# Far rows split by columns in the own part, and the order of V, xl and the products changed

### What is the reference?

```python
HW = einsum('bnf,fo->bno', x, W)
A_norm = relu((adj + adj.T) * 0.5)
D = sum(A_norm, axis=1)
d = where(D > 0, D ** -0.5, 0)
L = eye(N) - d[:, None] * A_norm * d[None, :]
y = layernorm(x + relu(einsum('nm,bmo->bno', L, HW)), axis=-1)   # no scale or shift, eps 1e-5
```

### Which lines change?

The relu of far_sum into S_hi and S_lo is taken by columns in the own part (one piece of 12 x 128 columns per own step on ScalarE and on VectorE) instead of by rows in the far part. ScalarE still takes the row sums of far_sum in the far part, now with its output in own_sum, and three rows ahead. All far_sum additions are on VectorE; GpSimd's quarter goes there. V is added from the rows before their relu, by an instruction that takes the relu itself. xl, V and the degree are reordered on VectorE. TensorE multiplies both xh products of a tile before it waits for xl, and takes the column sums at the places of a table. Epilogue and last two tiles are as before but for the order of their three products.

```diff
 ORING = 3
-AHEAD = 2
+AHEAD = 3
 X_PROMPT = 8
 X_LATE = 13
-LATE = 12
+DVE_LATE = 9
+DVE_LAG = 12
+ACT_LATE = 12
 LAST = 2
+COLUMNS = {(3, 1): [5], (4, 4): [6], (5, 4): [7], (6, 4): [8], (7, 4): [9], (8, 1): [10], (9, 0): [11], (10, 0): [12], (11, 0): [13], (11, 3): [14], (11, 4): [15]}
 def shell_parts(k, T, OWN):
...
         far_added = sem("far_added")
-        far_added_pool = sem("far_added_pool")
         own_copied = sem("own_copied")
         far_summed = sem("far_summed")
+        own_done = sem("own_done")
         hi_done = sem("hi_done")
+        sum_done = sem("sum_done")
         lo_done = sem("lo_done")
...
-                        sp.wait_ge(far_added, (FB - 1) * (old + 1))
-                        sp.wait_ge(far_added_pool, old + 1)
-                    elif old < T - 2:
+                        sp.wait_ge(far_added, FB * (old + 1))
+                    else:
                         sp.wait_ge(v_ready, old - OWN + 1)
+                        sp.wait_ge(relu_done, old - OWN + 1)
                 start = places[k]
...
                     inverse_root(k - 1)
-                if k < OWN:
-                    pool.wait_ge(shell_in[k][1], 16)
-                    i, j = (FB - 1) * GT, T - GT
-                    pool.tensor_tensor(far_sum[:, i:i + GT, cols(k)], by_tile(tiles(k, j, k, False, GT)),
-                                       by_tile(tiles(k, k, j, True, GT)), ALU.add).then_inc(far_added_pool, 1)
-                elif k == OWN:
+                if k == OWN:
...
-            def row_hi(k):
-                act.activation(S_own[:, k] if k < OWN else S_hi[:, k - OWN],
-                               own_sum[:, k] if k < OWN else far_sum[:, k - OWN], ACT.Relu,
-                               accum_out=row_part[:, k, 0:1]).then_inc(hi_done, 1)
+            def own_row(k):
+                act.wait_ge(own_added, k + 1)
+                if k:
+                    act.wait_ge(own_copied, k)
+                act.activation(S_own[:, k], own_sum[:, k], ACT.Relu, accum_out=row_part[:, k, 0:1]).then_inc(own_done, 1)
+            def split_hi(k):
+                act.wait_ge(far_added, FB * (k + 1))
+                act.activation(S_hi[:, :, cols(k)], far_sum[:, :, cols(k)], ACT.Relu).then_inc(hi_done, 1)
+            def own_part_sum(k):
+                if k == OWN:
+                    act.wait_ge(own_done, OWN)
+                    act.wait_ge(own_copied, OWN - 1)
+                if k >= 2 * OWN:
+                    act.wait_ge(sum_done, k - 2 * OWN + 1)
+                act.activation(own_sum[:, k % OWN], far_sum[:, k - OWN], ACT.Relu,
+                               accum_out=row_part[:, k, 0:1]).then_inc(sum_done, 1)
+            def far_part_sum(k):
+                act.wait_ge(row_added, k - OWN + 1)
+                act.activation(tiles(k, k, k, True, T - k), far_row(k), ACT.Relu, accum_out=row_part[:, k, 1:2])\
+                   .then_inc(relu_done, 1)
...
-                    act.wait_ge(own_added, k + 1)
-                    if k:
-                        act.wait_ge(own_copied, k)
-                    row_hi(k)
+                    own_row(k)
                     if k:
...
                            .then_inc(far_summed, 1)
+                    split_hi(k)
                 else:
+                    if k < ACT_LATE:
+                        x_hi(k - 1)
                     if k == OWN:
-                        act.wait_ge(far_added, (FB - 1) * OWN)
-                        act.wait_ge(far_added_pool, OWN)
                         for j in range(OWN, OWN + AHEAD):
-                            row_hi(j)
-                    if k < LATE:
+                            own_part_sum(j)
+                    far_part_sum(k)
+                    if k >= ACT_LATE:
                         x_hi(k - 1)
-                    act.wait_ge(row_added, k - OWN + 1)
-                    act.activation(far_row(k), far_row(k), ACT.Relu, accum_out=row_part[:, k, 1:2])\
-                       .then_inc(relu_done, 1)
-                    if k >= LATE:
-                        x_hi(k - 1)
-                    if k + AHEAD < T:
-                        row_hi(k + AHEAD)
+                    for j in range(2):
+                        if OWN + AHEAD + 2 * (k - OWN) + j < T:
+                            own_part_sum(OWN + AHEAD + 2 * (k - OWN) + j)
             x_hi(T - 1)
             def y_copied(u):
...
         def _(dve):
-            def row_lo(k):
+            def split_lo(k):
                 dve.wait_ge(hi_done, k + 1)
-                n = k - OWN
-                dve.scalar_tensor_tensor(out=S_lo[:, n], in0=far_sum[:, n],
-                                         scalar=0.0, in1=S_hi32[:, n], op0=ALU.max, op1=ALU.subtract)\
+                dve.scalar_tensor_tensor(out=S_lo[:, :, cols(k)], in0=far_sum[:, :, cols(k)],
+                                         scalar=0.0, in1=S_hi32[:, :, cols(k)], op0=ALU.max, op1=ALU.subtract)\
                    .then_inc(lo_done, 1)
             def x_lo(k):
...
             def own_sums(k):
                 dve.wait_ge(shell_in[k][1], 16)
-                for i in range(FB - 1):
+                for i in range(FB):
                     j = OWN + i * GT
...
-                    dve.wait_ge(hi_done, k + 1)
+                    dve.wait_ge(sum_done, k - OWN + 1)
                     dve.wait_ge(relu_done, k - OWN + 1)
...
             def column_adds(k):
                 if k < T - 1:
-                    dve.wait_ge(relu_done, k - OWN + 1)
+                    dve.wait_ge(row_added, k - OWN + 1)
                     if k > OWN:
...
                     beyond = V[:, (k + 1 - V0) * P:]
-                    dve.tensor_tensor(beyond, beyond, tiles(k, k, k + 1, False, T - k - 1), ALU.add)\
-                       .then_inc(v_ready, 1)
+                    dve.scalar_tensor_tensor(out=beyond, in0=tiles(k, k, k + 1, False, T - k - 1), scalar=0.0,
+                                             in1=beyond, op0=ALU.max, op1=ALU.add).then_inc(v_ready, 1)
...
                         own_diagonal(k - 1)
+                        split_lo(k - 1)
                     own_sums(k)
...
                         own_diagonal(k - 1)
-                        row_lo(k)
+                        split_lo(k - 1)
                     far_sums(k)
-                    if k < T - 1:
-                        row_lo(k + 1)
-                    if k < LATE:
-                        if k > OWN:
-                            x_lo(k - 1)
-                        degree_sum(k)
-                    else:
-                        degree_sum(k)
-                        x_lo(k - 1)
-                    column_adds(k)
+                    lagging = k - 1 if k < DVE_LAG else k - 2 if k > DVE_LAG else None
+                    if k >= DVE_LATE:
+                        column_adds(k)
+                    if lagging is not None and lagging >= OWN:
+                        x_lo(lagging)
+                    if k < DVE_LATE:
+                        column_adds(k)
+                    degree_sum(k)
+            x_lo(T - 2)
             x_lo(T - 1)
             def statistics(u):
...
             def far_transposes(k):
                 for i in range(FB):
-                    if i < FB - 1:
-                        pe.wait_ge(far_added, (FB - 1) * k + i + 1)
-                    else:
-                        pe.wait_ge(far_added_pool, k + 1)
+                    pe.wait_ge(far_added, FB * k + i + 1)
                     transposes(("far", k, i), [far_sum[:, j, cols(k)] for j in range(i * GT, (i + 1) * GT)])
             def column_sums(k):
...
-            def products(m, u):
-                b, t0, t1 = units[u]
-                if m < OWN:
-                    return pe.matmul(Y[u], xd[:, m % ORING, b * F:(b + 1) * F], S_own[:, m, t0 * P:t1 * P],
-                                     start=(m == 0), stop=False)
+            def own_products(m, u):
+                b, t0, t1 = units[u]
+                return pe.matmul(Y[u], xd[:, m % ORING, b * F:(b + 1) * F], S_own[:, m, t0 * P:t1 * P],
+                                 start=(m == 0), stop=False)
+            def hi_products(m, u):
+                b, t0, t1 = units[u]
                 n = m - OWN
-                for i, (xs, S) in enumerate(((xh, S_hi), (xh, S_lo), (xl, S_hi))):
-                    last = pe.matmul(Y[u], xs[:, n % XRING, b * F:(b + 1) * F], S[:, n, t0 * P:t1 * P],
-                                     start=False, stop=(m == T - 1 and i == 2))
-                return last
-            def wait_for_operands(m):
-                if m < OWN:
-                    pe.wait_ge(xd_ready, m + 1)
-                    pe.wait_ge(diag_done, m + 1)
-                else:
-                    pe.wait_ge(xl_ready, m - OWN + 1)
-                    pe.wait_ge(lo_done, m - OWN + 1)
-            def all_products(m, column=None):
-                wait_for_operands(m)
+                for S in (S_hi, S_lo):
```

(59 more changed lines are left out.)

### What did one profiled run look like?

How to read it: one execution, slowest core, us unless ns; L and a number is a source line. 1 busy time by engine, 2 the same in 40 slices (tenths; PEclk the granted TensorE clock), 3 DMA queues, 4 the chain that set the end, 5 groups by cost and what they waited for, 6 DMA issues and landing times. The chain is left out here.

```text
span 101.3 us, 1120 instructions; the slowest of 8 cores (98.7 to 101.3 us)
## 1 busy us (share of the span) xinstructions
PE 69.1 (68%) x328; PEld 51.8 (51%) x328; DVE 64.3 (63%) x135; ACT 53.6 (53%) x131; POOL 31.3 (31%) x38
## 2 busy tenths in 40 slices
PE   0030480499559999457877988997999999995000
PEld 0010270294253665035646667885888888993000
DVE  0220833913547419598999999999788540299980
ACT  5120057255057095828467477566764423788970
POOL 6000602702515203152441522443222120037760
PEclk9999999999985999999999999999999999999655
DMA  3978999999999999998999999999400000000145
GB/s 91 330 209 253 360 349 284 326 308 332 349 311 341 308 315 307 368 289 271 305 357 280 305 341 326 345 331 275 175 0 0 0 0 0 0 0 0 51 156 207
DMA packets 6052, 23.19 MB, mean 229 GB/s; under 512 B 672, under 2 KB 1312, under 8 KB 4896
## 3 DMA queue, kind: packets, MB, share of 16 engines
q1 hardware_dynamic: 6048, 23.14, 71.4%
HBM read 22.09 MB, written 1.05 MB: 228 GB/s over the span
## 5 line engine op out<-in xcount | busy, mean ns | idle before, releaser
L255 POOL TENSOR_TENSOR d<-degree,mhalf 128x1 f32<-128x1 f32 x16 | 16.0, 1001 | 44.1 <-DVE degree L446 25.3
L562 PE MATMUL psum<-S_hi,xh 128*128 128x512 f32 (+1 forms) x60 | 22.6, 377 | 2.5 <-DVE xl L391 2.5
L562 PE MATMUL psum<-S_lo,xh 128*128 128x512 f32 (+1 forms) x60 | 20.9, 348 | 0.0
L562 PE MATMUL psum<-S_hi,xl 128*128 128x512 f32 (+1 forms) x60 | 20.8, 347 | 0.0
L528 PE MATMUL psum<-ident,far_sum 128*128 128x128 f32 x48 | 9.7, 361 | 11.9 <-DVE far_sum L413 11.9
L327 ACT ACTIVATE psum<-psum 128x512 f32<-128x512 f32 x12 | 7.0, 584 | 18.3 <-PE psum L528 18.2
L558 PE MATMUL psum<-S_own,xd 128*128 128x512 f32 (+1 forms) x40 | 16.2, 555 | 0.0
L528 PEld LDWEIGHTS psum<-ident,far_sum 128*128 128x128 f32 x48 | 7.3, 183 | 14.2 <-DVE far_sum L413 14.1
L303 ACT ACTIVATE xh<-X,d 128x512 fp32r<-128x512 f32 x12 | 8.7, 721 | 11.2 <-POOL d L255 8.7
L413 DVE TENSOR_TENSOR far_sum<-shells 128x512 f32<-128x512 f32 x8 | 9.4, 1222 | 8.0 <-DMA shells<-in_adj 8.0
L339 ACT ACTIVATE shells<-shells 128x1536 f32<-128x1536 f32 (+11 forms) x12 | 10.8, 896 | 6.1 <-DVE shells L426 6.0
(11 more groups left out here) (41 smaller groups left out, 68.6 us busy)
## 6 DMA issues: line engine op xcount, KB each, us to landing
shells<-in_adj SPq DMA_DIRECT2D x5, 1536.0 KB, 13.2
X<-in_x SPq DMA_DIRECT2D x16, 256.0 KB, 10.9
shells<-in_adj SPq DMA_DIRECT2D x1, 1408.0 KB, 13.8
shells<-in_adj SPq DMA_DIRECT2D x1, 1280.0 KB, 12.8
shells<-in_adj SPq DMA_DIRECT2D x1, 1152.0 KB, 7.3
shells<-in_adj SPq DMA_DIRECT2D x2, 512.0 KB, 6.2
shells<-in_adj SPq DMA_DIRECT2D x1, 1024.0 KB, 11.0
shells<-in_adj SPq DMA_DIRECT2D x1, 896.0 KB, 9.5
```

Of the source, the lines that this page charges most:

```text
L255: pool.tensor_tensor(d[:, k:k + 1], degree[:, k:k + 1], mhalf[:, 0:1], ALU.pow).then_inc(d_ready, 1)
L562: last = pe.matmul(Y[u], xs[:, n % XRING, b * F:(b + 1) * F], S[:, n, t0 * P:t1 * P], start=False, stop=(m == T - 1 and i == 2))
```

### How long did it take before?

| | us |
|---|---|
| time, median of 3 (lowest, highest) | 102.17 (102.12, 102.45) |
| span of the profiled execution, slowest core (core 6) | 101.3 |
| its busy times: PE, DVE, ACT, POOL | 69.1, 64.3, 53.6, 31.3 |
| 40 to 50 us, of 10: PE, DVE, ACT busy | 6.46, 8.55, 5.69 |
| 50 to 60 us | 8.09, 9.63, 6.81 |
| 60 to 70 us | 9.60, 9.96, 6.65 |
| 80 to 90 us | 10.00, 3.64, 4.91 |

### What did the forecast say?

The bound was when TensorE gets going on the far rows, then its own work. Row 8 would start 0.8 us earlier with 22.5 us of products behind it unchanged, so 102.17 - 0.8 gives 101.4 us, range 99.4 to 103.0.

### Faster or slower?

New time over old: 1.018, so slower.

The changed kernel takes 103.87 us (103.77 to 104.21, four runs) against 102.15 us (101.94 to 102.45, four runs) for the kernel before: ratio 1.018, interval 1.0147 to 1.0213. It is 1.7 us slower. The forecast was 101.4 us, with a range up to 103.0.

A forecast was written before the change was run, and what follows sets the result against it.

The forecast's parts named there:

- the last pair of splits of far_sum: Last own step: the splits bring VectorE to 41.2 us, so row 4's addition starts there and not at 38.80.
- The other three splits: Own part, ScalarE and VectorE: the first three pairs of splits mostly fit into waits for shells.
- The step that failed: Far rows from row 4: VectorE's cycle some 0.6 us shorter per row, part lost waiting; row 8 at about 62.5 us.
- Row 4 itself: Start of the far rows on TensorE: row 4's xh products start near 46.9 us, as before, despite its later degree.
- The rival that it named: Far rows: row 4's late start (2.4 us) isn't won back, about 1 us left at row 8; 103.1 us, slower 0.23.
- GpSimd's additions on VectorE: VectorE takes GpSimd's four additions at little cost: its own take 0.68 us undisturbed, up to 1.76 beside GpSimd.
- The products behind row 8: TensorE from row 8 to the epilogue: 22.5 us of products, unchanged, almost without a gap.

### Why the kernel became slower and the forecast missed it

**The main cause.** In the rows up to 8 the change put xl directly behind the row sum on VectorE, V behind xl, and the degree behind V. xl of a row needs xh, xh needs d, and d is GpSimd's inverse root of the degree. That root takes 0.55 us alone but 1.87 to 1.46 us in the rows in question, beside the row sum that VectorE starts at about the same moment. VectorE then sat idle 1.26 us in each of rows 5 to 8 until xh was there, with V and the next degree still to come. The loop of degree, root, xh, xl, V and next degree took 18.95 us for four rows (from the root of row 4 to that of row 8), against 17.54 us on the slowest core before (17.5 to 18.4 over its cores), although an S_lo split of 0.68 us had gone from each row. It takes both the held root and the order, and taking away either one settled it. With the row sums of rows 5 to 8 waiting for d (root 0.55 us) the four rows took 16.87 us and the kernel 101.51 us; with V ahead of xl, and the root as long as ever, they took 16.93 us and the kernel 101.99 us. Against the kernel before these are ratios of 0.995 and 0.996, where the changed kernel had 1.018 (103.87 to 102.15 us). In the kernel before, V stood behind the degree and so outside this loop. No run put only that order back.

**Second cause: the split ahead of row 4.** The forecast said that the last pair of splits of far_sum, in the last own step, delays row 4 by 2.4 us. It does, by 1.76 us: from the root of row 3 to that of row 4 it took 4.62 us before and 6.38 us after. A split of 1.76 us and a wait of 0.62 us for S_hi stand there in place of a split of 0.68 us. With that split moved behind the degree of row 4 the kernel took 102.75 us, 1.1 less. The other three splits mostly fit into waits, as forecast: from VectorE's first work to the root of row 3 the median core took 31.4 us against 31.0 before.

**The step that failed** was "From there each row's cycle on VectorE is some 0.6 us shorter, but part goes into waiting for inverse root and xh". The forecast had TensorE start row 4 at 46.9 us and row 8 at 62.5, 15.6 us later; it took 18.39 us (16.48 before). From root to root the cycle was not shorter but 0.35 us longer per row (1.41 by 4). The forecast named the wait but gave it no size; its times leave some 0.4 us a row for it. The wait was 1.26 us a row, and V, now ahead of the degree, came behind it. The root's 1.87 us stood in the trace of the kernel before, beside the V addition of 1.62 us. It cost nothing there: V, the row sum and a split, 3.9 us of work, filled VectorE's time up to xl, and V itself did not delay the next degree. After the change, row 4 to row 5 adds up from the trace as 1.88 us for the root, 0.72 for xh, 0.67 for xl, 1.40 for V and 0.20 for the degree, 4.9 us with the gaps left out, and the roots of rows 4 and 5 lie 5.15 us apart.

**Row 4 itself** was to start on TensorE "as before", and it nearly did: 9.22 us after the root of row 3 against 8.92 before. That was partly luck. The forecast's degree at 44.8 us and first product at 46.9 leave 2.1 us for the root and xh, where the kernel before needed 3.0 us from the start of that degree (42.26) to the end of xh (45.25). It was made good by a delay smaller than priced (1.76 us for 2.5).

**The rival that it named** was close to this: that the late start isn't won back as the row cycle stays a chain of degree, inverse root, xh and xl. It was given 103.1 us and the smaller chance. The chain was right as far as it went, and its size too small: it expected a late start that stays, and the chain also grew, with V in it.

**GpSimd's additions on VectorE** were forecast to cost little, and did: three additions take 1.89 us in a row (685 ns each), where two beside GpSimd had taken 2.37.

**The products behind row 8** were taken as unchanged at 22.5 us (22.34 by the start times used here). They took 21.43 us, mainly as the column sums no longer make TensorE wait for V, which had cost 0.74 us once before:

```profile
70.63 0.35 PE L551 MATMUL psum<-ones,V 128*128 128x1 f32 x2 [0.74 <-DVE V L456]
```

The xh products ahead of xl let TensorE start row 8 2.28 us after its root in place of 3.24. These two gave back 1.9 of the 3.2 us lost before. The sum of these parts is 1.3 us on the profiled cores; the measured difference is 1.7 us. Not all of it lies within the cores' spans. In 19 executions of the kernel before, the time was 1.74 to 1.84 us above the span of the slowest core, and in the four of the changed kernel 2.19 to 2.47. That is some 0.5 us, and its cause is open.

The Trainium skill says of the pair of SBUF ports that VectorE and GpSimd share (SBUF — State Buffer, "SBUF: two separate sides") that whichever of them comes first holds it for its whole instruction, VectorE with two SBUF inputs among them. These traces agree for VectorE first: a root that started 0.16 us behind a row sum of 1.61 us took 1.87 us, and it made no difference by which of two instructions the sum was taken. For GpSimd first they don't show it: on the one core of the changed kernel where shells came late and the root came first (46.84 us, 0.55 us long), a row sum recorded from 46.94 us took 1.49 us, no longer than without a root beside it (1.48).

### What carries over to other kernels?

Before a reorder, follow one iteration round the loop through every engine, with the durations that the trace shows next to the neighbours they will have, and compare that sum with the work of the busiest engine; taking work off the busiest engine gains nothing once the loop of waits is the longer one. Look for small operations of GpSimd that are several times longer in some places than in others (here 1.87 us and 0.55): they are cheap only while nothing waits for them. Putting other work of the same engine between a producer and its late consumer (V between row sum and xl) was worth as much here (16.93 us for four rows) as taking the hold away (16.87).

### What did the runs show of the hardware?

- A one-column GpSimd operation took 0.55 us alone. Started just behind a long VectorE operation with two operands in SBUF it took 0.26 us more than that one: 2.01 us beside a scalar_tensor_tensor of 1.75 us, 1.87 beside a tensor_tensor of 1.61.
- Which of the two starts first mattered. With the root at 46.84 and the row sum at 46.94 us, the root took 0.55 us and the row sum 1.49, its usual length; with the row sum 0.16 us ahead the root took 1.3 us more.
- Late data went with a faster core: the one whose row sums waited for shells, and whose roots took 0.55 to 0.57 us, ended at 97.7 us, 2.5 us and more ahead of the other seven.
